# First combine stage of a macaron block: one expert's rows gated on ScalarE and added on GpSimd

### What is the reference?

```python
x = x + 0.5 * ffn(layernorm(x))          # comb[:, e] * swiglu_e(normed), top 2 of 8, + shared expert
x = x + attention(layernorm(x))          # 16 heads of 8, softmax, relative positions
x = x + 0.5 * ffn(layernorm(x))
```

### What was edited?

In the first combine stage alone, ScalarE multiplies the first expert's rows of block s in place by their gates, four activations of 128x128, ahead of the copy of f1c_xT of block s-2. GpSimd adds the 128x512 product to the residual, ahead of its work on the statistics of block s-1. VectorE waits for that and adds the second expert's rows only, four instructions. The second combine stage does what it did.

```diff
-        KC, KA = 2 * JT, 2 * JT
+        KC, KA = (2 if last else 1) * JT, 2 * JT
         if not last:
+            s_g1, s_c1 = S("gated"), S("first_added")
...
             def emit(s):
+                if s.on(0, NB):
+                    x = XR[:, bass.ds(JT * s.n(), JT), :]
+                    wait(pool, (s_g1, JT * s.n(1)))
+                    nc.gpsimd.tensor_tensor(x, x, Y[s.slot()][:, 0, :, :], ALU.add).then_inc(s_c1, 1)
                 if s.on(-1, NB):
                     q = s.slot(-1)
                     wait(pool, (s_A, KA * s.n()))
...
                     wait(dve, (s_ga[q], 16 * TOPK * (s.lap(-1) + 1)))
-                    for k, gate in ((0, G1), (1, G2)):
+                    if not last:
+                        wait(dve, (s_c1, s.n()))
+                    for k, gate in ((0, G1), (1, G2))[0 if last else 1:]:
                         for j in range(JT):
...
-                        wait(dve, (s_cb, KC * s.n(-1) + JT * (k + 1)))
+                        wait(dve, (s_cb, KC * s.n(-1) + (JT * (k + 1) if last else JT)))
...
             def emit(s):
+                if s.on(0, NB):
+                    q = s.slot()
+                    wait(act, (s_ga[q], 16 * TOPK * (s.lap() + 1)))
+                    for j in range(JT):
+                        y = Y[q][:, 0, j, :]
+                        nc.scalar.activation(y, y, ACT.Copy, scale=G1[:, bass.ds(JT * s.n() + j, 1)]).then_inc(s_g1, 1)
                 if s.on(-2, NB):
                     q2 = s.slot(-2, 2)
                     wait(act, (s_tp, s.n(-1)), (s_mm, 3 * s.n(-2)))
```

### What did one profiled run look like?

How to read it: one execution, slowest core, us unless ns; L and a number is a source line. 1 busy time by engine, 2 the same in 40 slices (tenths; PEclk the granted TensorE clock), 3 DMA queues, 4 the chain that set the end, 5 groups by cost and what they waited for, 6 DMA issues and landing times. The chain is left out here.

```text
span 2518.7 us, 66201 instructions
## 1 busy us (share of the span) xinstructions
PE 2124.5 (84%) x22736; PEld 1270.9 (50%) x22737; DVE 1915.8 (76%) x3457; ACT 1264.0 (50%) x3000; POOL 1595.9 (63%) x3000
## 2 busy tenths in 40 slices
PE   3663899957599999999999999999994877399990
PEld 2442899953244444444444444444442544399990
DVE  2554566659599999999999999999992455366666
ACT  1221555534366666666666666666661222255550
POOL 1777455532477777777777777777771576556550
PEclk9666899988799999999999999999996666599995
DMA  5112222236301110011100111100003121322227
GB/s 167 43 42 64 65 71 71 69 98 219 104 2 23 23 23 9 17 23 23 23 23 2 23 23 23 23 15 10 6 6 118 42 71 43 67 72 71 71 65 207
DMA packets 146911, 136.07 MB, mean 54 GB/s; under 512 B 34741, under 2 KB 123062, under 8 KB 146166
## 3 DMA queue, kind: packets, MB, share of 16 engines
q1 hardware_dynamic: 126662, 95.98, 14.5%
q0 software_dynamic: 17408, 35.82, 4.5%
q10 hardware_dynamic: 2608, 1.12, 0.3%
HBM read 71.87 MB, written 60.98 MB: 53 GB/s over the span
## 5 line engine op out<-in xcount | busy, mean ns | idle before, releaser
L1038 PE MATMUL ps_scores<-keys,stat 64*64 64x512 f32 x4096 | 967.1, 600 | 29.5 <-POOL stat L996 21.3
L1049 PE MATMUL ps_scores<-rel_windows,stat 64*64 64x512 f32 x4096 | 966.6, 601 | 0.0
L1127 ACT ACTIVATE probs<-ps_scores,neg_max 128x512 f32<-128x512 f32 x1024 | 695.3, 683 | 454.4 <-DVE neg_max L1100 453.1
L1100 DVE TENSOR_REDUCE neg_max<-ps_scores 128x2 f32<-128x1024 f32 x512 | 615.3, 1202 | 39.2 <-PE ps_scores L1049 28.9
L1081 DVE STREAM_TRANSPOSE probs_T<-probs 128x1024 f32<-128x1024 f32 x512 | 628.9, 1228 | 4.4 <-ACT probs L1127 4.4
L994 POOL TENSOR_TENSOR stat<-queries,mask_block 64x128 f32<-64x128 f32 x1024 | 479.5, 468 | 224.7 <-PE ps_scores L1049 140.0
L1038 PEld LDWEIGHTS ps_scores<-keys,stat 64*64 64x64 f32 x4096 | 276.2, 132 | 539.3 <-issue 207.8
L996 POOL TENSOR_TENSOR stat<-queries,mask_block 64x128 f32<-64x128 f32 x1024 | 438.0, 428 | 76.9
L1017 PEld LDWEIGHTS ps_values<-probs_T,values_diag 128*32 128x32 f32 x8192 | 209.9, 110 | 207.6 <-issue 204.5
L1017 PE MATMUL ps_values<-probs_T,values_diag 128*32 128x128 f32 x8192 | 277.7, 277 | 2.9 <-DVE probs_T L1081 2.9
L1049 PEld LDWEIGHTS ps_scores<-rel_windows,stat 64*64 64x64 f32 x4096 | 255.2, 131 | 1.0 <-issue 0.8
(11 more groups left out here) (243 smaller groups left out, 3201.1 us busy)
## 6 DMA issues: line engine op xcount, KB each, us to landing
qkv_record<-f1c_rec SPq DMA_DIRECT2D x16, 768.0 KB, 3.8
f1x_Xs<-dispatched SPq DMA_DIRECT2D x72, 129.0 KB, 2.2
f2x_Xs<-dispatched SPq DMA_DIRECT2D x72, 129.0 KB
f1c_Y<-expert_out SPq DMA_DIRECT2D x32, 256.0 KB, 4.2
f2c_Y<-expert_out SPq DMA_DIRECT2D x32, 256.0 KB, 3.8
keys<-qkv_record SPq DMA_DIRECT2D x16, 256.0 KB
queries<-qkv_record SPq DMA_DIRECT2D x16, 256.0 KB
queries<-qkv_record SPq DMA_DIRECT2D x128, 32.0 KB
```

The source lines that it names most:

```text
L1038: m = nc.tensor.matmul(out, SQ[n % NS][0:64, h, :, :].rearrange("p h a -> p (h a)"), KT[q][0:64, h, :], start=True, stop=False)
L1049: m = nc.tensor.matmul(out, SQ[n % NS][64:128, h, :, :].rearrange("p h a -> p (h a)"), R[64:128, w0:w0 + L], start=False, stop=True)
L1100: nc.vector.reduce_max(nmx[U % NPAIR][:], psS[U % NPAIR][:], AX, negate=True).then_inc(s_mx, 1)
L1127: nc.scalar.activation(Pr[s][:, n % 2, :], psS[s][:, n % 2, :], ACT.Exp, bias=nmx[s][:, n % 2:n % 2 + 1], accum_out=rs[:, G % 2, tt:tt + 1 ...
```

### How long did it take before?

| | before |
| --- | --- |
| time, median of 3 | 2520.16 us (2518.56 to 2520.36) |
| profiled execution | 2520.85 us, span 2518.7 us |
| busy: PE, DVE, ACT, POOL | 2124.5, 1915.8, 1264.0, 1595.9 us |
| first combine's additions to the residual | 548.1 to 631.7 us (first and last start) |
| its copies of f1c_xT, first and last start | 556.4 and 639.7 us |
| its last eviction ends | 643.9 us |
| attention's matmuls L1038 and L1049 | 967.1 and 966.6 us busy |

### What was expected?

The prediction took ScalarE's chain of copy, projections, evictions and added products to bound the first combine stage. Blocks 0.1 us longer, 14 x 0.1 = 1.4 us, plus about 0.3 us at the start, gave 2522 us, range 2515 to 2532.

### What happened to the run time?

Run time stayed within half a per cent, up by 0.44%.

The changed kernel takes 2530.97 us (median of 8, 2525.68 to 2532.86) against 2519.71 us (median of 8, 2518.18 to 2520.48) before: ratio 1.0044, 95% interval 1.0033 to 1.0055. It is slower by about 11 us, more than the 5.0 us that count as a difference here.

What follows compares the result with a forecast made beforehand.

Steps and rivals of the forecast that it cites:

- ScalarE's chain replaces VectorE as the bound: First combine stage: VectorE falls to about 4.2 us a block; ScalarE's chain becomes 5.1 to 5.2 us, 6.7 at half clock.
- Four products at 0.9 us: ScalarE, just ahead of the copy of f1c_xT: four gate products estimated at 0.9 us, from a 269 ns 128x128 copy.
- about a fifth of the stage stays at half clock: First combine stage: about a fifth at half clock, read from the granted 0.86 to 0.91 of the kernel before.
- the prediction's own prices: First combine stage, length of one block: 6.7 us at half clock, 5.15 us at full clock.
- The sum: First combine stage: mean block about 5.65 us where it was 5.55, 14 x 0.1 = 1.4 us more.
- The start-up, 0.3 us: Start of the first combine stage: products and addition come ahead of the first VectorE work, about 0.3 us more.
- The way to the other side: Rival, first combine stage: TensorE idle longer, mostly half clock; 6.2 us blocks add 10 us, 2530 us; slower given 0.36.
- the likeliest case: Whole kernel: time counted as the same as before, chance 0.50, with 2522 us predicted.
- GpSimd's addition: First combine stage, 512 columns: estimated at 1.1 us; over 1.6 us would make it clearly slower (slower in all 0.36).
- The expected gain of fewer VectorE additions: First combine stage: four of eight VectorE additions go, about 1.2 us of 2.29 a block, a gain eaten by ScalarE.

### Why was the prediction close in mechanism and too low in size?

The main cause of the 11 us: the four gate products lie on ScalarE between the last eviction of a block and the copy that TensorE waits for. They take 1.17 us there, and that makes a block 6.96 us when TensorE's projections run at half clock, where the same chain was 5.81 us before; and such blocks became more, nine of fifteen where there had been six. At full clock the products cost nothing: a block is 5.26 us with them and 5.26 to 5.55 us without. Without the products the kernel took 2519.26 us; with the products in place and TensorE kept at full clock by one useless matmul a block it took 2515.04 us.

- **That ScalarE's chain replaces VectorE as the bound** was right. Copy follows products with no wait, the blocks are 5.26 us at full clock, where 5.1 to 5.2 was said, and VectorE's busy time fell from 18 to 12 us of 20.
- **Four products at 0.9 us** was low. They measure 1.17 us from the first to the copy, 389 ns each with overlap. The 269 ns row that it came from is a copy out of PSUM with a constant scale; these read SBUF and take their scale from a column, and no run separates the two. That makes 6.96 us at half clock, where 6.7 was said: 0.26 us in each of eight blocks, about 2 us.
- **That about a fifth of the stage stays at half clock** is the step that failed, and the larger part. It failed twice. A mean clock of 0.90 (565 to 635 us) is a fifth of the time, but a block at half clock spends only about half of its time there: before, six of the fifteen blocks were such blocks, not three. And the share was carried over from the kernel before, though the change alters what TensorE does in a block: after, there were nine such blocks, and the mean clock from 565 to 635 us was 0.82, 36% of the time at half clock. By the prediction's own prices, 6.7 and 5.15 us, nine such blocks in place of three are 6 x 1.55 = 9.3 us.
- **The sum** doesn't follow from its own terms. Four fifths at 5.15 us and one fifth at 6.7 us give a mean block of 5.46 us, less than the 5.55 before, and not 5.65; that needs a third of the blocks at half clock. It also counts 14 blocks where the copies give 15. The mean measured was 6.26 us (93.9 / 15).
- **The start-up, 0.3 us**, was low too: the first block took 7.93 us and not 5.52, at half clock with products ahead of its second copy. As its first copy came 1.3 us earlier, the second came 1.1 us late.
- **The way to the other side**, TensorE idle longer and at half clock for most of the stage, 6.2 us a block and 2530 us, is what happened in size: 6.26 us a block and 2530.97 us. By blocks it was most of the stage, nine of fifteen; by time it was 36%. That TensorE's longer idle time is the reason is not shown (see "Open"). This was given as the rival and not as the likeliest case; the likeliest case of no change did not come. That the time lay inside the range, 2515 to 2532 us, is owed to the rival and not to the sum that gave 2522.
- **GpSimd's addition** as the other way to a clear loss, had it taken over 1.6 us, did not come: it was put at 1.1 us and took 1.27. With it on VectorE the kernel took 2527.37 us, with the same two block lengths.
- **The expected gain of fewer VectorE additions** was said to be eaten by ScalarE. That holds for the change, but it isn't all. With the products out of the chain, whether removed or issued a block ahead (2518.48 us), the kernel is still only level with before. There GpSimd's addition runs beside the normalisation and stretches it from 1.12 to 2.05 us, and VectorE's wait ahead of it grows from 0.20 to 0.40 us, because the shorter additions no longer cover GpSimd's reciprocal root. Together that is 1.13 of the 1.27 us saved. This is read from the traces; no run took the addition away with the products off the chain, so its size alone isn't isolated.

Open: which feature of TensorE's work brings the half clock. Neither the length of its idle time nor the number of its matmuls tells the kernels apart. From 605 to 640 us the change had 50 matmul records and a clock of 0.76; the run with the products behind the copy had 55 and a clock of 1.00, though TensorE sat idle for 2.50 us and more before the transposes of each block, longer than the 1.98 us in the change:

```profile
612.09 0.66 PE L907 MATMUL f1c_psT<-ident,f1c_xn 128*128 128x128 f32 x4 [2.50 <-DVE f1c_xn L851]
618.78 0.66 PE L907 MATMUL f1c_psT<-ident,f1c_xn 128*128 128x128 f32 x4 [2.51 <-DVE f1c_xn L851]
```

What the runs do show is that 0.8 us more work a block, behind the transposes, keeps the clock full in the change and in the kernel before.

### What carries over to other kernels?

Before giving an idle engine work, find the place in its program order: 1.17 us between an eviction and a copy that TensorE awaits cost 11 us in sixteen blocks, all of it through blocks at half clock, and the same work a block ahead, in a wait, cost nothing. Check also what later work of the same step depends on it, since behind the copy but for the same block it closed a loop and cost 20 us. Where a block's chain runs through TensorE, cost it at both clocks, and don't carry over the share at half clock from a kernel whose TensorE work is laid out differently. Count the blocks at half clock from their own rows: a share of time is not a share of blocks.

### What did the runs show of the hardware?

TensorE's granted clock can be lifted by useless work: with a 128x384 matmul of 0.81 us in each block it was 1.00 from 560 to 640 us, where it had been 0.75 to 0.96, and the changed kernel fell by 15.9 us. The clock changes inside a block of 7 us: 0.50 in its projections and 1.00 in its transposes, eight blocks in a row, with TensorE idle for no more than 1.98 us at a time. The Trainium skill, page "TensorE: Matmul & The Clock Gate", section "What's actually happening", says that the throttled state is the default and that activity releases it. The runs with the extra matmul agree; why the run with the products behind the copy kept a clock of 1.00 from 605 to 640 us is not explained by it alone.

A GpSimd tensor_tensor of 1.26 us held up a VectorE tensor_scalar that started beside it: four of them took 2.05 us and not 1.11, the longest single one 1.29 us. The statistics were not held up: in the changed kernel the four that start at 549.00 us took 0.87 us, inside an addition that runs from 548.79 to 550.10 us, and 0.86 or 0.87 us without one. The Trainium skill, page "SBUF — State Buffer", section "SBUF: two separate sides", says that GpSimd and VectorE share a pair of ports under an exclusive lock, which a GpSimd instruction takes, and a VectorE one only in a 2-port performance mode or with two inputs in SBUF, and that whichever starts first keeps it for the whole instruction. The 1.29 us, about one addition, agrees; in which mode the tensor_scalar ran no run here shows.
